# Out-projection of a state-space block by token halves, split weights made by ScalarE and GpSimd, and weight rotations placed around LayerNorm

## The edit

The norm weight is multiplied into w_out (a further ScalarE pass over each of its 8 tiles) in place of the gated tokens. The lo parts of w_out move from VectorE to GpSimd, which makes them in its chunk loop, behind its own work for the chunk. The gated tokens of the first half are split and squared during the last chunk, and TensorE does three of eight tiles of that half, and the eight sums of squares, at the end of the scan phase. In the out phase the first half ends first, so that its residual, LayerNorm and transposes run while TensorE works on the second. Six of the eight late blocks of w_down and the residual are loaded in the scan phase. Their rotations are placed as three before the second half's transposes, two behind them, and three behind the Hadamard products of the tokens.

```diff
+SCAN_LATE, FIRST_OUT, LATE_BY_VECTOR, LATE_FIRST, LATE_SECOND = 4, 3, 2, 3, 5
...
+def gated_parts(xt_hi, xt_lo):
+
+    return [t[1][:].rearrange("p k c -> p (k c)").rearrange("p (h t c) -> p h t c", h=OT, t=TI) for t in (xt_hi, xt_lo)]
+
+
+def out_products(nc, dst, w_hi, w_lo, yg_hi, yg_lo, half, t):
+
+    wo_hi, wo_lo = (w[:, out_slot(t)].rearrange("p k m -> p (k m)") for w in (w_hi, w_lo))
+    hi, lo = yg_hi[:, half, t, :], yg_lo[:, half, t, :]
+    nc.tensor.matmul(dst[:], hi, wo_hi, start=(t == 0), stop=False)
+    nc.tensor.matmul(dst[:], hi, wo_lo, start=False, stop=False)
+    return nc.tensor.matmul(dst[:], lo, wo_hi, start=False, stop=(t == TI - 1))
...
+            sp.wait_ge(z_done, TI)
+            sp.wait_ge(csp_ready, 1)
+            sp.wait_ge(dtt_ps, NBK)
+            for n in range(SCAN_LATE):
+                sp.dma_start(late_mem[:, n, :], wd[:, EARLY + n, :]).then_inc(late_in[0], 16)
+            sp.wait_ge(o_st_ps, NCH - 1)
+            for i in range(2):
+                sp.dma_start(spare[:, TI + i, :], wd[:, EARLY + SCAN_LATE + i, :]).then_inc(late_in[1], 16)
+            sp.wait_ge(yd_done, GRP * NCH)
+            sp.dma_start(x1[:], a["u"][TOK0[NBK]:].rearrange("(t p) d -> p t d", p=P)).then_inc(residual_in, 16)
...
                 last_times_cb(j)
+                for t in range(sum(O_SHARE[:j]), sum(O_SHARE[:j + 1])):
+                    pool.wait_ge(o_scaled_hi, 2 * t + 2)
+                    nc.gpsimd.tensor_tensor(flat(w_lo[:, out_slot(t)]), o_raw[:, t, :], flat(r32(w_hi[:, out_slot(t)])), ALU.subtract)\
+                        .then_inc(o_lo, 1)
...
                 for t in range(o_split, o_split + O_SHARE[j]):
                     act.wait_ge(o_in[t // HALF], 16)
-
+                    act.wait_ge(fv_in, 16)
+                    nc.scalar.activation(o_raw[:, t, :], o_raw[:, t, :], ACT.Copy, scale=nw[:, t:t + 1]).then_inc(o_scaled_hi, 1)
+                    act.wait_ge(o_scaled_hi, 2 * t + 1)
                     act.wait_ge(proj_ps, PI0[NBK + 1])
-                    nc.scalar.activation(flat(w_hi[:, out_slot(t)]), o_raw[:, t, :], ACT.Copy).then_inc(o_hi, 1)
+                    nc.scalar.activation(flat(w_hi[:, out_slot(t)]), o_raw[:, t, :], ACT.Copy).then_inc(o_scaled_hi, 1)
                 o_split += O_SHARE[j]
-            act.wait_ge(o_hi, TI)
+            act.wait_ge(y_fin, NCH // 2)
+            nc.scalar.activation(yg_hi[:, 0], y[:, :, 0:P], ACT.Copy).then_inc(first_squared, 1)
+            act.wait_ge(yd_done, GRP * (NCH - 1))
+            nc.scalar.activation(first_sq, y[:, :, 0:P], ACT.Square).then_inc(first_squared, 1)
...
-                if j:
-
-                    for t in range(o_split, o_split + O_SHARE[j - 1]):
-                        dve.wait_ge(o_hi, t + 1)
-                        nc.vector.tensor_tensor(flat(w_lo[:, out_slot(t)]), o_raw[:, t, :], flat(r32(w_hi[:, out_slot(t)])), ALU.subtract)\
-                            .then_inc(o_lo, 1)
-                    o_split += O_SHARE[j - 1]
+                if j == NCH - 1:
+                    dve.wait_ge(first_squared, 1)
+                    nc.vector.tensor_tensor(yg_lo[:, 0], y[:, :, 0:P], r32(yg_hi[:, 0]), ALU.subtract).then_inc(yg_lo_done, 1)
...
+            def first_out():
+
+                for t in range(FIRST_OUT):
+                    pe.wait_ge(o_lo, t + 1)
+                    if t == 0:
+                        pe.wait_ge(yg_lo_done, 1)
+                        pe.wait_ge(state_done, NCH - 1)
+                    out_products(nc, first_half, w_hi, w_lo, yg_hi, yg_lo, 0, t)
+
+            def first_sums():
+
+                pe.wait_ge(first_squared, 2)
+                for t in range(TI):
+                    nc.tensor.matmul(pj[1][:, 0:1], first_sq[:, t, :], ones[:, 0:1], start=(t == 0), stop=(t == TI - 1))
...
+            first_out()
+            first_sums()
...
-            sp.dma_start(x1[:], a["u"][TOK0[NBK]:].rearrange("(t p) d -> p t d", p=P)).then_inc(residual_and_late_in, 16)
             wd, ro = (w.rearrange("(p b) c -> p b c", b=NI) for w in (w_down, rotd))
-            for e in range(2):
+            for n in range(SCAN_LATE + 2, LATE):
+                sp.dma_start(late[n], wd[:, EARLY + n, :]).then_inc(late_in[n // 2 - 1], 16)
+            for e in range(GU_RAW):
                 load_gu(sp, e)
             for n in range(LATE):
-                sp.dma_start(spare[:, n, :], wd[:, EARLY + n, :]).then_inc(residual_and_late_in, 16)
-            for e in range(2, GU_RAW):
-                load_gu(sp, e)
-            sp.wait_ge(residual_and_late_in, 16 * (1 + LATE))
-            for n in range(LATE):
-                sp.wait_ge(late_done, n + 1)
-                sp.dma_start(ro[:, EARLY + n, :], spare[:, n, :]).then_inc(stored, 16)
+                late_out(sp, n + 1)
+                sp.dma_start(ro[:, EARLY + n, :], late[n]).then_inc(stored, 16)
             sp.wait_ge(stored, 16 * LATE)
...
+            for i in range(OT):
+                pool.wait_ge(ms_done, i + 1)
+                nc.gpsimd.tensor_scalar(ve[:, i:i + 1], ms[:, i:i + 1], EPS, None, ALU.add).then_inc(root_step, 1)
+                pool.wait_ge(root_step, 2 * i + 1)
+                nc.gpsimd.tensor_tensor(g_rs[:, i:i + 1], ve[:, i:i + 1], neg_half[:, i:i + 1], ALU.pow).then_inc(g_rs_done, 1)
+                pool.wait_ge(g_rs_done, i + 1)
+                pool.wait_ge(var_ready, i + 1)
+                nc.gpsimd.tensor_scalar(ve[:, i:i + 1], mv[:, i, 1:2], EPS, None, ALU.add).then_inc(root_step, 1)
+                pool.wait_ge(root_step, 2 * i + 2)
+                nc.gpsimd.tensor_tensor(rs[:, i:i + 1], ve[:, i:i + 1], neg_half[:, i:i + 1], ALU.pow).then_inc(rs_ready, 1)
...
+            def high_tokens(i):
+
+                act.wait_ge(xnt_ps, i + 1)
+                for k in range(KD):
+                    c0 = k % 2 * P
+                    nc.scalar.activation(f_hi[:, k, i * P:(i + 1) * P], tok_ps[i][k // 2][:, c0:c0 + P], ACT.Copy,
+                                         scale=su_ug[:, k:k + 1]).then_inc(xt_hi_done, 1)
+
+            def take_late(n):
+                act.wait_ge(late_ps, n + 1)
+                nc.scalar.activation(late[n], dn_ps[n % 2][:], ACT.Copy).then_inc(late_done, 1)
...
+            for h in range(2):
+                tiles = slice(h * HALF, (h + 1) * HALF)
+                nc.scalar.activation(yg_hi[:, 1, tiles, :], y[:, tiles, P:2 * P], ACT.Copy).then_inc(yg_hi_done, 1)
+            for h in range(2):
+                tiles = slice(h * HALF, (h + 1) * HALF)
+                if h == 0:
+                    nc.scalar.activation(ms[:, 0:1], first_sum[:, 0:1], ACT.Copy, scale=1.0 / DI).then_inc(ms_done, 1)
+                nc.scalar.activation(sq[:, tiles, :], y[:, tiles, P:2 * P], ACT.Square).then_inc(squared, 1)
             act.wait_ge(norm_ps, 1)
-            nc.scalar.activation(ms[:], n_ps[:, 0:OT], ACT.Copy, scale=1.0 / DI).then_inc(ms_done, 1)
+            nc.scalar.activation(ms[:, 1:2], n_ps[:, 1:2], ACT.Copy, scale=1.0 / DI).then_inc(ms_done, 1)
             high_weights(0)
             high_weights(1)
-            for n in range(LATE):
-                act.wait_ge(late_ps, n + 1)
-                nc.scalar.activation(spare[:, n, :], gu_ps[n % 2][:], ACT.Copy).then_inc(late_done, 1)
-            for k in range(KD):
-                act.wait_ge(xnt_ps, k // 2 + 1)
-                nc.scalar.activation(f_hi[:, k, :], xt_ps[k // 2][:, k % 2 * OWN:(k % 2 + 1) * OWN], ACT.Copy,
-                                     scale=su_ug[:, k:k + 1]).then_inc(xt_hi_done, 1)
+            high_tokens(0)
+            for n in range(LATE_BY_VECTOR, LATE_FIRST):
+                take_late(n)
+            high_tokens(1)
+            for n in range(LATE_FIRST, LATE_SECOND):
+                take_late(n)
             for o in range(KD):
                 act.wait_ge(xh_ps, o + 1)
                 nc.scalar.activation(xh_hi[:, o, :], hr_ps[o % 2][:, 0:OWN], ACT.Copy).then_inc(xh_hi_done, 1)
+            for n in range(LATE_SECOND, LATE):
+                take_late(n)
             high_weights(2)
...
+            for h in range(2):
+                tiles = slice(h * HALF, (h + 1) * HALF)
+                dve.wait_ge(yg_hi_done, h + 1)
+                nc.vector.tensor_tensor(yg_lo[:, 1, tiles, :], y[:, tiles, P:2 * P], r32(yg_hi[:, 1, tiles, :]), ALU.subtract)\
+                    .then_inc(yg_lo_done, 1)
...
+            def residual(i):
+                dve.wait_ge(out_done, i + 1)
+                dve.wait_ge(g_rs_done, i + 1)
                 nc.vector.scalar_tensor_tensor(x1[:, i, :], o_ps[i][:], g_rs[:, i:i + 1], x1[:, i, :], ALU.mult, ALU.add)\
                     .then_inc(x1_done, 1)
-            for i in range(OT):
                 dve.wait_ge(x1_done, i + 1)
-                chain.inc(nc.vector.bn_stats(stats[:, i, :], x1[:, i, :]))
-            for i in range(OT):
-                chain.wait(dve, OT - 1 - i)
```

(209 more changed lines are left out.)

## The program it belongs to

```python
# L = 2048 tokens, D_MODEL = 512, D_INNER = 1024, 64 heads, INTER = 2048
def attn(u, ...):                                  # u is LayerNorm(x)
    z, xBC, dt = split(u @ in_proj_w.T)
    xBC = silu(causal_conv4(xBC) + conv_b)
    y = chunked_scan(xh, softplus(dt + dt_bias), -exp(A_log), B, C) + xh * D
    yg = y * silu(z)
    yn = yg * rsqrt(mean(yg * yg, -1) + EPS) * norm_weight
    return yn @ out_proj_w.T

def ffn(v, ...):                                   # v is LayerNorm(x)
    v = fwht(v * SU_ug) / SCALE
    h = silu(v @ W_gate.T * s_gate) * (v @ W_up.T * s_up)
    h = fwht(h * SU_dp) / SCALE
    return h @ W_down.T * s_down

x = x + attn(layernorm(x))
x = x + ffn(layernorm(x))
```

## Where the time went without the edit

| what | us |
|---|---|
| median of 3 runs (376.33 to 376.52) | 376.38 |
| the profiled execution, its own time | 372.64 |
| its span on the slowest core, core 6 (cores: 365.6 to 370.8) | 370.8 |
| busy: PE, PEld, DVE, ACT, POOL | 326.7, 261.5, 254.5, 192.3, 119.1 |
| last DVE operation of the scan phase (y times z) begins | 258.17 |
| first ACT operation of the out phase begins | 259.38 |
| first and last out product on PE begin | 260.46, 273.52 |
| gated sums on PE: begin, and next product | 271.90, 272.27 |
| first Hadamard product of the tokens | 286.71 |
| one lo subtraction on POOL, 128x512 (L1394) | 1.33 |
| rotated rows DRAM to SBUF, issue to landing | 2.8 |

### One profiled run, no edit

One profiled execution on the slowest core, in us unless ns is written; L12 is line 12 of the kernel. 1 busy time (PEld: TensorE's weight loads), 2 busy tenths in 40 slices (PEclk: granted clock), 3 DMA queues, 4 the chain that ended last, 5 costly groups with the idle time before them and its releaser, 6 DMA issues. The chain is left out here.

```text
span 370.8 us, 5982 instructions; the slowest of 8 cores (365.6 to 370.8 us)
## 1 busy us (share of the span) xinstructions
PE 326.7 (88%) x2136; PEld 261.5 (71%) x2136; DVE 254.5 (69%) x465; ACT 192.3 (52%) x363; POOL 119.1 (32%) x171
## 2 busy tenths in 40 slices
PE   1558799999999999999999988964977899999994
PEld 1448677777777867778988864442753899999993
DVE  2468986889979986799598538987627265444424
ACT  2465275457654286336642487532636575556631
POOL 4356432301231122303122414312013266555530
PEclk9959899999999999999899999998899899999999
DMA  6993302032000057000800134000898457552201
GB/s 176 300 313 111 114 5 27 0 114 57 1 2 0 0 145 196 0 3 0 110 6 0 24 93 150 8 3 3 216 325 311 141 170 230 174 190 63 58 0 57
DMA packets 21157, 36.11 MB, mean 97 GB/s; under 512 B 4488, under 2 KB 6280, under 8 KB 20616
## 3 DMA queue, kind: packets, MB, share of 16 engines
q1 hardware_dynamic: 19016, 34.42, 30.2%
q0 software_dynamic: 2112, 1.31, 2.8%
HBM read 32.12 MB, written 4.92 MB: 100 GB/s over the span
## 5 line engine op out<-in xcount | busy, mean ns | idle before, releaser
L1032 PE MATMUL pj<-xt_hi,w_hi 128*128 128x512 f32 (+4 forms) x208 | 82.8, 398 | 11.0 <-ACT dt_heads L643 6.6
L1034 PE MATMUL pj<-xt_hi,w_lo 128*128 128x512 f32 (+4 forms) x208 | 74.2, 357 | 0.0
L1033 PE MATMUL pj<-xt_lo,w_hi 128*128 128x512 f32 (+4 forms) x208 | 74.0, 356 | 0.0
L605 ACT ACTIVATE raw<-pj 128x512 f32<-128x512 f32 (+1 forms) x46 | 23.4, 509 | 67.6 <-PE pj L1034 67.5
L1032 PEld LDWEIGHTS pj<-xt_hi,w_hi 128*128 128x128 f32 (+1 forms) x208 | 41.0, 197 | 20.0 <-POOL w_lo L457 10.9
L1033 PEld LDWEIGHTS pj<-xt_lo,w_hi 128*128 128x128 f32 (+1 forms) x208 | 41.1, 197 | 8.1 <-issue 3.5
L793 DVE SCALAR_TENSOR_TENSOR even_blocks<-raw,scan_vectors,even_blocks 128x256 f32<-128x256 f32 (+1 forms) x84 | 44.0, 586 | 1.7 <-ACT even_blocks L606 1.6
L1034 PEld LDWEIGHTS pj<-xt_hi,w_lo 128*128 128x128 f32 (+1 forms) x208 | 40.7, 196 | 5.8
L793 DVE SCALAR_TENSOR_TENSOR odd_blocks<-raw,scan_vectors,odd_blocks 128x512 f32<-128x512 f32 x54 | 38.3, 770 | 0.1
L1632 PE MATMUL gu_ps<-xt_hi,gu_w_hi 128*128 128x256 f32 x128 | 36.3, 283 | 0.9 <-DVE xt_lo L1549 0.9
L1634 PE MATMUL gu_ps<-xt_hi,gu_w_lo 128*128 128x256 f32 x128 | 36.2, 283 | 0.0
(11 more groups left out here) (226 smaller groups left out, 701.6 us busy)
## 6 DMA issues: line engine op xcount, KB each, us to landing
gu_w_raw<-in_w_gate SPq DMA_DIRECT2D x16, 256.0 KB, 3.7
gu_w_raw<-in_w_up SPq DMA_DIRECT2D x16, 256.0 KB, 4.8
dn_w_raw<-rotated_dram SPq DMA_DIRECT2D x16, 256.0 KB, 2.8
u_tiles<-in_u SPq DMA_DIRECT2D x3, 1024.0 KB, 9.8
odd_blocks<-in_w_in SPq DMA_DIRECT2D x10, 256.0 KB, 10.4
odd_blocks<-in_w_out SPq DMA_DIRECT2D x2, 1024.0 KB, 8.6
odd_blocks<-in_w_down SPq DMA_DIRECT2D x8, 256.0 KB, 7.8
rotated_dram<-odd_blocks SPq DMA_DIRECT2D x8, 256.0 KB, 2.8
```

Source lines behind the costliest of these rows:

```text
L605: nc.scalar.activation(raw[:, ci % NSL, HALO:HALO + size], src[:, 0:size], ACT.Copy)
L1032: nc.tensor.matmul(dst, w_hi[:, n, k, 0:m], hi[:, k], start=(k == 0), stop=False)
L1033: nc.tensor.matmul(dst, w_hi[:, n, k, 0:m], lo[:, k], start=False, stop=False)
L1034: ins = nc.tensor.matmul(dst, w_lo[:, n, k, 0:m], hi[:, k], start=False, stop=(k == KD - 1))
```

## On the chip

Run time went up by 2.2%.

The changed kernel takes 384.73 us (median of 5 runs, 383.73 to 386.3) against 376.38 us before: ratio 1.0215, 95% interval 1.0155 to 1.0275. It is slower by about 8 us. On the chip of the experiments it took 381.84 us against 373.66 us, ratio 1.0200 (1.0145 to 1.0255). Some executions of every kernel run in a slower state, in which the cores of a die are granted a lower clock, so the ratios and all times from the chip of the experiments leave those out. The profile shown here is from there (381.1 us, span 379.3 us on core 6), since in the first profiled execution TensorE was granted a lower clock in part of the feed-forward net (0.81 to 0.82 between 320 and 330).

A forecast was written before the change was run, and what follows sets the result against it. The prediction took TensorE to bound the kernel, though it waits where the change acts. Its terms, -0.5 + 5 = +4.5 us, were put a little lower, at 380.0 us, as part of either wait may be absorbed; range 372.5 to 385.5.

The forecast's parts named there:

- GpSimd's lo parts: Chunk loop: the state decay stands behind three lo parts, VectorE stands about 5 us longer, the last chunk ends 4 us later.
- The middle stage: Chunk loop's end to gate products: earlier loads and hidden rotations bring about 5 us; gate products begin near 292.7, hardly earlier.
- the sums: Sums of squares on TensorE: 16 instead of 2 add 2 to 3 us, against three tiles done early.
- The trip through DRAM: Start of gate products: ScalarE's first down copy waits for the last rotations' round trip, delaying the first SiLU; about 5 us lost.
- either wait may be absorbed: Closing allowance: part of either wait may be absorbed, so the likeliest case is put a little lower, at 380.0 us.
- The way to the other side: GpSimd's parts don't delay the decay, two gate products cover the DRAM trip: about 371.5 us; faster given 0.28.

## Looking back

### Why the prediction was right in direction and too low in size

**The main cause.** The change added waits that stem from the order of work in in-order queues. GpSimd makes the lo parts of w_out ahead of the next chunk's state decay, and ScalarE makes the first down part, which needs a trip through DRAM, ahead of the first SiLU. Letting GpSimd make its parts one chunk later brought the changed kernel from 381.84 to 375.80 us; putting all late rotations ahead of the Hadamard products brought it to 375.57; both together to 369.95, 3.7 us below the kernel before (373.66). So the two orders cost 11.9 us, and the rest of the change gains 3.7 us.

**GpSimd's lo parts (right mechanism, mis-sized).** The prediction said that the decay would stand behind three lo parts, that VectorE would wait about 5 us, that the next chunks would repeat it, and that the last chunk would end 4 us later. VectorE waited 5.13 and 4.91 us. The chunk loop, from the first state addition to the last y times z, became 5.8 us longer (37.6 against 31.9 us); that its end stands only 4.0 us later in the trace (262.14 against 258.17) is luck, as the loop began 1.8 us earlier in that execution. VectorE idles 9.7 us longer in the loop and is busy 3.9 us less: it is rid of 5.05 us of lo parts of w_out, but has a new subtraction of 1.45 us, the lo part of the gated tokens, which the prediction left out. GpSimd's last multiplication is late too: it took 2.24 us beside that subtraction, in place of 1.27 us in the other chunks, and TensorE's last 16 products of the chunk waited for it. With these waits TensorE was granted a clock of 0.50 to 0.71 in most of the stretch from 238 to 263, where it had 1.00 before up to 253. With the lo parts one chunk later the loop took 30.3 to 30.5 us on five of eight cores and 33.0 to 33.4 us on three, so the order cost some 4 to 7 us there.

**The middle stage (right in kind, mis-sized).** From the end of the loop to the first gate product the prediction's terms leave a gain of 4.5 us (5 us from the transfers and hidden rotations, early out products, less 2 to 3 us for the sums, for gate products 0.5 us earlier behind a loop that ends 4 us later). It gained 2.0 us on the slowest core: 33.0 against 35.0. The transfers that led the chain before are off it, and the part behind the out-projection took 13.5 us in place of 19.4, as much as the prediction asked for and more. What it had too low is the sums of squares and the clock. The sums took 3.4 us for the first half, at half clock, and 1.7 us for the second, 16 instructions each, where 4 instructions took 0.4 us for both halves before: 4.7 us more, not 2 to 3. And 18 products of 128x512 ran 0.43 us apart at half clock in place of 0.23, where 8 did before, about 2 us more. Both are read from the traces; no run changed the sums alone. The gate products began 2.0 us later in the trace (295.16 against 293.19).

**The trip through DRAM (right mechanism, mis-sized).** The prediction put the loads some 3 us behind the first gate product, 2.8 us to land, and the loss at about 5 us. They were issued 3.3 us behind it and took 3.53 us. The stage from the first gate product to the end lost 6.5 us: TensorE waited 4.66 us, and then ran at half clock for another 4.7 us, which the prediction did not count. Work that takes 4.7 us at half clock takes half of that at the full one, so this is about 2.3 us. Wait and clock together are 7.0 us, which is what the stage got back when the rotations went ahead of the Hadamard products (77.1 us in place of 84.1). The Trainium skill, TensorE: Matmul & The Clock Gate, Part 1, has the array's clock fall to 1.2 GHz when it idles; the trace agrees, at 0.50 from 304 to 310.

**The sum.** The prediction's terms gave +4.5 us, and it then took off some as "either wait may be absorbed". The three stages of the traces give +5.8, -2.0 and +6.5, so +10.3 us, of which the medians show 8.2 to 8.35 us. Little was absorbed: TensorE was busy for 94% of the stage behind the first gate product before, so it had little idle time to give to a wait. The direction held, the range (372.5 to 385.5) held the 384.73 us, and the likeliest time was 4.7 us too low, as all three terms were taken too small: the waits in the loop by 1.8 us, the sums and the clock in the middle stage by 2.5, and the trip through DRAM by 1.5.

**The way to the other side.** The prediction said that without both waits the kernel would take about 371.5 us, 4.9 us below before. With both mended it was 3.7 us below before on the same chip, so the gain that the change is about is real, if smaller.

### What to carry to other kernels

Work moved to an idle engine takes a place in that engine's queue: read what stands behind it there and when that is needed, not how idle the engine is. GpSimd was busy for 32% of the span, and 3.8 us of moved work in front of a decay that had to be early made VectorE wait 5 us in each of two chunks, while the same work one chunk later left neither wait. When work on the critical engine is put off to a later gap, follow its output to the first one that needs it: three rotations behind the Hadamard products saved TensorE about 1.3 us against the same three ahead of them, but made a round trip of 5.5 us through DRAM part of the chain, which cost 7.0 us. And count a wait of TensorE as the wait and what the half-clock stretch behind it costs. Where a clock differs from core to core, compare a stage on all cores before a gain or a loss is put down to it.

### What the runs showed of the hardware

- The same GpSimd multiplication, 128x512, took 1.27 us in the other chunks and 2.24 us beside a VectorE subtraction of two SBUF tiles (258.07 to 259.52, in the changed kernel). The other way round a VectorE multiplication of two SBUF tiles took 0.69 us, and 1.58 us beside GpSimd's multiplication and the lo part behind it (in the kernels with the lo parts one chunk later). The Trainium skill, GPSIMD Engine Reference, section 1 (Specifications), says that GpSimd shares its SBUF interfaces with VectorE, with contention for VectorE instructions that have two SBUF inputs; these numbers agree.
- In the first profiled execution of the changed kernel all eight cores were granted 0.81 to 0.82 of the clock between 320 and 330, in the kernel before and in the changed kernel beside the experiments all eight had 1.00. The Trainium skill, TensorE: Matmul & The Clock Gate, Part 1, tells of a peak-current limiter that takes a whole die to 13/16, which is 0.8125; the rows agree in size. The page has it hold while the load of the cores lasts; in the other two executions TensorE was just as busy on all eight cores and had 1.00, and there the measurement decides. Why it set in only in the one is open, and was not tried; the loss of the change is there without it.
